# Attention splits copied by GpSimd, bias products joined, other orders, and more products of zeros

### What is the reference?

```python
q = (x @ wq + bq).reshape(B, SQ, 16, 8)          # k and v alike
scores = einsum('bqhd,bkhd->bhqk', q, k) / sqrt(8)
a = softmax(where(mask, scores, -inf))
x = layernorm(x + einsum('bhqk,bkhd->bqhd', a, v).reshape(B, SQ, 128) @ wo + bo)
...
h = gelu(einsum('td,edf->etf', x, w1) + b1)      # 8 experts, hidden width 512
out = einsum('etd,te->td', einsum('etf,efd->etd', h, w2) + b2, combine)
x = layernorm(x + out)
```

### Which lines change?

Five things change together. ScalarE writes one copy of high and one of middle instead of three and two; GpSimd copies them to the other places (`copy_high`, `copy_middle`), and the transposes wait for GpSimd. The bias of a projection is added by one product over all its tiles instead of one per tile; in layers 1 and 2 that product has 128 rows, of which all but the first are zeros. The keys ctx2 share a buffer of rests with another step. The orders of all engines and the banks are new. The products of zeros are 37 instead of 30, stand at other places, and read 256 columns of zeros twice instead of 512 once.

```diff
@@ ScalarE
                 def high(what, key):
...
                     at = 2 * HD if what == "k" else 0
-                    to = by_token(what, key)[:, :, at:at + 3 * HD].rearrange("p h (s e) -> p h s e", s=3)
-                    src = at_bank("proj", what, key)[:, 0:wide(what, key)].rearrange("p (h o e) -> p h o e", o=1, e=HD)
-                    act.copy(to, src.to_broadcast([P, wide(what, key) // HD, 3, HD])).then_inc(done["high"], 1)
+                    src = at_bank("proj", what, key)[:, 0:wide(what, key)].rearrange("p (h e) -> p h e", e=HD)
+                    act.copy(by_token(what, key)[:, :, at:at + HD], src).then_inc(done["high"], 1)
                 def middle(what, key):
...
-                    src = rest_of[what, key][:, 0:wide(what, key)].rearrange("p (h o e) -> p h o e", o=1, e=HD)
-                    act.copy(to, src.to_broadcast([P, wide(what, key) // HD, 2, HD])).then_inc(done["middle"], 1)
+                    at = HD if what == "k" else 3 * HD
+                    src = rest_of[what, key][:, 0:wide(what, key)].rearrange("p (h e) -> p h e", e=HD)
+                    act.copy(by_token(what, key)[:, :, at:at + HD], src).then_inc(done["middle"], 1)
@@ GpSimd
+                def copy_high(what, key):
+                    pool.wait_ge(done["high"], NTH["high", what, key])
+                    at = 3 * HD if what == "k" else HD
+                    src = by_token(what, key)[:, :, at - HD:at].rearrange("p h (o e) -> p h o e", o=1)
+                    to = by_token(what, key)[:, :, at:at + 2 * HD].rearrange("p h (o e) -> p h o e", o=2)
+                    pool.tensor_copy(to, src.to_broadcast([P, wide(what, key) // HD, 2, HD])).then_inc(done["copy_high"], 1)
+                def copy_middle(what, key):
+                    pool.wait_ge(done["middle"], NTH["middle", what, key])
+                    at = HD if what == "k" else 3 * HD
+                    pool.tensor_copy(by_token(what, key)[:, :, 5 * HD:6 * HD], by_token(what, key)[:, :, at:at + HD])\
+                        .then_inc(done["copy_middle"], 1)
@@ TensorE, project
-                    for t in range(wide(what, key) // P):
...
-                        pe.matmul(to, rows_in, weight(l, 1 if what == "k" else 0), start=t == 0, stop=False, skip_group_check=True)
-                        last = pe.matmul(to, one_row[:, :], bias, start=False, stop=True, skip_group_check=True)
+                    for t in range(nt):
...
+                        pe.matmul(dst[:, t * P:(t + 1) * P], rows_in, weight(l, 1 if what == "k" else 0), start=t == 0, stop=False,
+                                  skip_group_check=True)
+                    if l == 0:
...
+                        one, bias = one_row[:, :], biases[:, at:at + 1, :].to_broadcast([1, nt, P])
+                    else:
...
+                        one, bias = late_one[:, :], late_biases[:, at:at + 1, :].to_broadcast([P, nt, P])
+                    last = pe.matmul(dst[:, 0:nt * P].rearrange("p (t d) -> p t d", d=P), one, bias, start=False, stop=True,
+                                     skip_group_check=True)
@@ TensorE, turn_keys (turn_queries alike)
-                    pe.wait_ge(done["middle"], NTH["middle", "k", key])
+                    pe.wait_ge(done["copy_high"], NTH["copy_high", "k", key])
+                    pe.wait_ge(done["copy_middle"], NTH["copy_middle", "k", key])
@@ TensorE, spin
-                        pe.matmul(dst[:, :], warm[:, 0:P], warm[:, :], start=True, stop=True, skip_group_check=True)
+                        pe.matmul(dst[:, :].rearrange("p (t d) -> p t d", t=2), warm[:, 0:P],
+                                  warm[:, :].rearrange("p (o d) -> p o d", o=1).to_broadcast([P, 2, 2 * P]), start=True, stop=True, skip_group_check=True)
```

More of the change, by code:

```diff
@@ L106 @@
 PE_TEXT = """
[L107 to L125, removed]
@@ L126 @@
-h.1.3@4 h.1.2@1 logits.1@5 h.1.7@3 h.1.5@0 h.1.0@7 out.1.7@6 out.1.5@2 out.1.0@4 h.1.1@5 share_turn.1@1 h.1.6@3 b2.1@0
-h.1.4@7 out.1.1@1 out.1.6@5 out.1.4@0 out.1.2@3 out.1.3@2
+spin.6@7 spin.8@0 proj.k.ctx0@0 spin.2@1 proj.q.0@1 spin.5@2 proj.q.1@2 turn_k.ctx0.1@3 turn_q.0.0@4 turn_k.ctx0.0@5
+turn_q.0.1@6 v.ctx0@7 a.0.0@0 a.0.6@1 a.0.4@3 a.0.7@2 a.0.5@4 a.0.1@5 a.0.3@6 a.0.10@0 a.0.13@7 a.0.2@3 a.0.9@6 proj.k.ctx2@5
+v.ctx2@1 turn_q.1.1@6 turn_q.1.0@2 a.0.8@4 a.0.14@3 a.0.15@7 a.0.11@1 turn_max.0.0@0 a.0.12@4 b.0.1@3 b.0.2@7 b.0.0@0 b.0.8@1
@@ new lines @@
+b.0.3@4 a.1.6@3 a.1.4@2 a.1.14@7 a.1.0@5 turn_max.0.1@1 a.1.1@6 a.1.11@0 av.0.0@5 a.1.5@2 a.1.2@4 b.0.4@1 av.0.1 b.0.6@6
+b.0.9@2 b.0.7@1 a.1.3@3 b.0.5@0 a.1.8@4 a.1.7@7 a.1.15@6 a.1.13@2 turn_k.ctx2.1@3 a.1.9@1 a.1.10@4 av.0.2 turn_max.1.0@0
+av.0.3 a.1.12@7 b.1.1@3 b.1.3@1 b.1.2@4 turn.0@6 turn_max.1.1@2 b.1.8@0 b.1.0@5 turn_back.0@7 turn_k.ctx2.0@3 b.1.5@1 y.0@4
+av.1.0@6 b.1.7@2 b.1.4@0 b.1.9@7 av.1.1 b.1.6@5 av.1.2 turn_z.0@4 av.1.3 proj.k.self0@3 turn.1@1 v.self0@2 proj.q.2@0
+spin.2@7 turn_back.1@7 turn_k.self0.1@5 turn_k.self0.0@4 y.1@6 turn_q.2.0@3 spin.4@2 a.2.5@2 a.2.1@1 a.2.6@0 a.2.2@7 a.2.0@5
@@ new lines @@
+a.2.4@6 turn_z.1@4 a.2.3@3 a.2.7@2 proj.q.3@1 v.self1@7 proj.k.self1@5 turn_max.2.0@4 turn_q.3.0@3 spin.1@2 b.2.0@2 b.2.2@1
+b.2.3@7 turn_max.2.1@0 b.2.1@6 turn_k.self1.1@4 b.2.5@3 turn_k.self1.0@5 b.2.4@2 av.2.0@1 b.2.6@0 a.3.3@7 av.2.1 a.3.5@6
+a.3.4@4 a.3.2@3 a.3.7@5 a.3.0@2 a.3.15@0 b.2.7@7 av.2.2 a.3.1@6 av.2.3 a.3.6@4 a.3.8@5 turn.2@2 a.3.9@7 a.3.10@0 a.3.12@3
+a.3.14@1 turn_max.3.0@6 a.3.11@4 a.3.13@5 turn_back.2@0 b.3.3@2 b.3.2@6 y.2@4 b.3.7@0 b.3.1@5 b.3.0@2 b.3.6@6 b.3.4@3 b.3.5@4
+av.3.0@0 turn_max.3.1@1 turn_z.2@5 av.3.1 proj.q.4@2 b.3.9@6 b.3.10@7 b.3.12@3 b.3.15@4 b.3.13@1 turn_q.4.0@5 b.3.14@2
@@ new lines @@
+b.3.11@6 b.3.8@7 a.4.1@3 a.4.6@1 a.4.7@4 a.4.3@5 a.4.2@2 a.4.0@6 a.4.5@3 av.3.2 a.4.4@7 av.3.3 turn_max.4.0@1 spin.1@6
+turn.3@6 b.4.4@2 turn_max.4.1@5 b.4.0@4 b.4.1@7 turn_back.3@3 b.4.5@0 b.4.2@1 av.4.0@6 b.4.3@2 y.3@5 av.4.1 av.4.2 av.4.3
+turn_z.3@4 spin.1@7 turn.4@7 proj.q.5@0 spin.1@3 turn_back.4@3 spin.2@1 y.4@1 turn_q.5.0@5 spin.4@2 a.5.6@2 a.5.1@6 a.5.0@4
+turn_z.4@7 a.5.5@0 a.5.3@3 a.5.4@1 a.5.2@5 a.5.7@2 logits.0@6 h.0.6@7 h.0.2@3 h.0.0@2 h.0.4@6 out.0.2@4 turn_max.5.0@1
+out.0.0@7 b.5.0@5 b.5.4@0 b.5.1@3 turn_max.5.1@2 share_turn.0@6 out.0.4@1 b.5.5@5 av.5.0@2 b.5.2@3 av.5.1 b.5.3@6 av.5.2
@@ L128 @@
+b2.0@0 av.5.3 h.0.5@5 turn.5@3 h.0.3@6 turn_back.5@0 h.0.1@1 out.0.5@2 y.5@4 out.0.3@7 h.0.7@3 out.0.1@5 turn_z.5@0 out.0.6@6
+h.1.2@2 logits.1@4 h.1.5@1 h.1.0@7 h.1.3@3 out.1.5@5 out.0.7@0 out.1.3@6 h.1.1@4 h.1.4@2 share_turn.1@1 h.1.6@7 b2.1@3
+out.1.1@0 out.1.4@4 out.1.6@1 h.1.7@2 out.1.2@3 out.1.0@7 out.1.7@6
 """
 ACT_TEXT = """
-high.k.ctx0 high.q.0 middle.k.ctx0 middle.q.0 keep_k_even.ctx0.0 keep_k_even.ctx0.1 high.q.1 high.k.ctx2 keep_v.ctx0
-middle.q.1 keep_v.ctx2 exp.0.1 exp.0.3 exp.0.8 middle.k.ctx2 exp.0.0 exp.0.2 exp.0.4 exp.0.5 exp.0.9 exp.0.6 exp.0.7 keep_o.0
@@ L133 @@
[L133 to L137, removed]
@@ L138 @@
-exp.3.13 keep_o.3 exp.4.0 exp.4.4 exp.4.1 keep_back.3 exp.4.2 exp.4.5 exp.4.3 keep_o.4 keep_x.3 high.q.5 keep_back.4
-middle.q.5 keep_x.4 gelu.0.0 gelu.0.7 gelu.0.4 gelu.0.6 exp.5.0 exp.5.5 exp.5.4 exp.5.1 exp.5.2 gelu.0.1 exp.5.3 keep_o.5
-gelu.0.3 keep_back.5 gelu.0.2 gelu.0.5 keep_x.5 gelu.1.3 gelu.1.2 gelu.1.7 gelu.1.5 gelu.1.0 gelu.1.1 gelu.1.6 gelu.1.4
+high.k.ctx0 middle.k.ctx0 high.q.0 middle.q.0 high.q.1 keep_k_even.ctx0.1 middle.q.1 keep_k_even.ctx0.0 keep_v.ctx0
+high.k.ctx2 keep_v.ctx2 exp.0.1 exp.0.2 exp.0.8 exp.0.0 middle.k.ctx2 exp.0.3 exp.0.4 exp.0.6 exp.0.9 exp.0.7 exp.0.5
@@ new lines @@
+keep_k_even.ctx2.1 keep_o.0 exp.1.1 exp.1.3 exp.1.2 exp.1.8 keep_back.0 exp.1.0 keep_k_even.ctx2.0 exp.1.5 exp.1.7 exp.1.4
+exp.1.9 exp.1.6 keep_x.0 keep_o.1 high.k.self0 middle.k.self0 keep_v.self0 high.q.2 keep_back.1 middle.q.2
+keep_k_even.self0.1 keep_k_even.self0.0 keep_x.1 high.q.3 keep_v.self1 middle.q.3 high.k.self1 exp.2.0 middle.k.self1 exp.2.2
+exp.2.3 exp.2.1 keep_k_even.self1.1 exp.2.5 keep_k_even.self1.0 exp.2.4 exp.2.6 exp.2.7 keep_o.2 keep_back.2 exp.3.3 exp.3.2
+exp.3.7 exp.3.1 exp.3.0 exp.3.6 exp.3.4 exp.3.5 keep_x.2 high.q.4 exp.3.9 middle.q.4 exp.3.10 exp.3.12 exp.3.13 exp.3.15
@@ L141 @@
+exp.3.14 exp.3.11 exp.3.8 keep_o.3 exp.4.4 exp.4.0 exp.4.1 exp.4.5 keep_back.3 exp.4.2 exp.4.3 keep_o.4 keep_x.3 high.q.5
+keep_back.4 middle.q.5 keep_x.4 gelu.0.6 gelu.0.2 gelu.0.0 gelu.0.4 exp.5.0 exp.5.1 exp.5.4 exp.5.5 exp.5.2 exp.5.3 keep_o.5
+gelu.0.5 keep_back.5 gelu.0.3 gelu.0.1 gelu.0.7 keep_x.5 gelu.1.2 gelu.1.5 gelu.1.0 gelu.1.3 gelu.1.1 gelu.1.4 gelu.1.6
+gelu.1.7
 """
 DVE_TEXT = """
-rest.k.ctx0 rest.q.0 low.k.ctx0 low.q.0 keep_k_odd.ctx0.0 keep_k_odd.ctx0.1 keep_q.0.0 keep_q.0.1 max.0.12 max.0.2 max.0.7
@@ L145 @@
[L145 to L159, removed]
@@ L160 @@
-acc.1.0 acc.1.1 acc.1.6 acc.1.4 acc.1.2 acc.1.3 stats_out.1 last.1
+rest.k.ctx0 low.k.ctx0 rest.q.0 low.q.0 keep_k_odd.ctx0.1 rest.q.1 keep_q.0.0 keep_k_odd.ctx0.0 keep_q.0.1 low.q.1 max.0.0
```

(48 more changed lines are left out.)

29 lines of the change are left out of this document (15 added, 14 removed).

### Where does the old version spend its time?

One profiled execution on the slowest core, in us unless ns is written; L12 is line 12 of the kernel. 1 busy time (PEld: TensorE's weight loads), 2 busy tenths in 40 slices (PEclk: granted clock), 3 DMA queues, 4 the chain that ended last, 5 costly groups with the idle time before them and its releaser, 6 DMA issues.

```text
span 147.5 us, 3661 instructions; the slowest of 8 cores (143.9 to 147.5 us)
## 1 busy us (share of the span) xinstructions
PE 135.2 (92%) x1392; PEld 101.0 (68%) x1392; DVE 89.0 (60%) x276; ACT 82.5 (56%) x197; POOL 33.6 (23%) x79
## 2 busy tenths in 40 slices
...
PEclk9999965999999999999999999999999599888997
...
DMA packets 4803, 6.99 MB, mean 47 GB/s; under 512 B 937, under 2 KB 2481, under 8 KB 4786
## 3 DMA queue, kind: packets, MB, share of 16 engines
...
HBM read 6.63 MB, written 0.13 MB: 46 GB/s over the span
## 4 chain that ended last, share of the span: by engine, by line
PE 60%; DVE 15%; issue 11%; ACT 10%; POOL 2%; POOLq 0%; ACTq 0%; DVEq 0%
PE bank L1061 11%; DVE neg_max L723 8%; PE bank L1038 6%; PE bank L1117 6%; PE bank L933 5%; PE bank L1125 4%; PE bank L932 4%; PE bank L1007 4%; PE bank L1141 4%; ACT probs L492 4%; PE bank L980 3%; PE bank L992 2%; PE bank L950 2%; PE bank L1042 2%; PE bank L966 2%
## 5 line engine op out<-in xcount | busy, mean ns | idle before, releaser
L723 DVE TENSOR_REDUCE neg_max<-bank 128x2 f32<-128x308 f32 (+2 forms) x72 | 34.8, 541 | 4.0 <-PE bank L1007 3.1
L492 ACT ACTIVATE probs<-bank 128x512 f32<-128x512 f32 x48 | 26.3, 608 | 10.2 <-PE bank L1038 6.3
L625 POOL TENSOR_TENSOR rstd<-var_eps,minus_half 128x1 f32<-128x1 f32 (+1 forms) x6 | 3.6, 607 | 65.0 <-DVE var_eps L787 65.0
L1117 PE MATMUL bank<-x_t,w 128*128 128x128 f32 x128 | 17.3, 291 | 0.0
L1117 PEld LDWEIGHTS bank<-x_t,w 128*128 128x128 f32 x128 | 16.2, 204 | 0.4 <-issue 0.3
L524 ACT ACTIVATE long_q_tok<-bank,cols 128x128 f32<-128x128 f32 x32 | 9.1, 373 | 7.2 <-PE bank L1117 7.2
L1141 PE MATMUL bank<-warm 128*128 128x512 bf16 x30 | 10.2, 469 | 1.2 <-DVE warm L663 1.2
L1061 PE MATMUL bank<-probs,v_ctx 128*32 128x256 f32 (+1 forms) x128 | 8.7, 346 | 2.4 <-ACT probs L492 1.6
L1007 PE MATMUL bank<-k_ctx,q_a 128*128 128x308 bf16 x48 | 9.6, 302 | 0.4 <-DVE q_a L714 0.3
L1038 PE MATMUL bank<-q_b,k_self 128*128 128x128 bf16 x96 | 9.4, 219 | 0.3 <-DVE q_b L741 0.2
L1125 PE MATMUL bank<-w,long_q_tok 128*128 128x128 f32 x64 | 9.4, 302 | 0.0
(11 more groups left out here) (166 smaller groups left out, 259.4 us busy)
## 6 DMA issues: line engine op xcount, KB each, us to landing
...
rows<-in_rows SPq DMA_DIRECT2D x1, 704.0 KB, 10.2
...
```

What stands on the lines that cost most here:

```text
L492: act.activation(to, at_bank("b", u, n)[:, 0:cols_of], ACT.Exp, scale=SCALE).then_inc(done["exp"], 1)
L723: dve.tensor_reduce(neg_max[u][:, t, heads[0]:heads[-1] + 1], src, AX.X, ALU.max, negate=True)\
L1117: last = pe.matmul(dst[:, c * P:(c + 1) * P], w1[:, e, c * P:(c + 1) * P], x_t[NL][:, P * t:P * (t + 1)], start=True, stop=True)
```

### How fast was the old version?

| | value |
|---|---|
| time, median of 3 | 147.82 us |
| profiled execution, its own time | 149.24 us |
| its span (slowest core, 7) | 147.5 us |
| spans of the 8 cores | 143.9 to 147.5 us |
| mean granted clock, core 0 / core 7 | 0.988 / 0.945 |
| TensorE busy | 135.2 us (92%) |
| VectorE / ScalarE / GpSimd busy | 89.0 / 82.5 / 33.6 us |
| products of zeros | 30, 10.2 us |
| share of the chain that ended last: TensorE / VectorE / issue / ScalarE / GpSimd | 60 / 15 / 11 / 10 / 2% |
| bias products (L933) in that chain | 5% |

### Did it help?

The edit saved 5.1% of the run time.

The changed kernel takes 140.29 us, the median of 4 runs (140.14 to 140.52), against 147.8 us before; the ratio is 0.9492 with a 95% interval of 0.9476 to 0.9509. Timed once more later, it took 140.33 us. That is 7.5 us less, where 3.2 us were forecast.

What follows compares the result with a forecast made beforehand. The prediction took a chain mostly through TensorE, with every projection on it, to bound the kernel. Its sum was 147.8 - 2.2 - 1.6 + 0.2 + 0.4 = 144.6 us, 8 times in 10 between 142.3 and 146.8 us.

Steps and rivals of the forecast that it cites:

- The joined bias products: Projections throughout: six wide ones save about 2.8 us and four narrow ones about 0.8 us; 2.2 us counted at the end.
- the cut for time beside the path: Projections: only 2.2 us of the bias products' saving counted at the end, since VectorE's maxima hold parts of the stages.
- the late dips: Clock falling to half late in the kernel on the slowest core; probably stays, nothing certain counted.
- The early dip: Clock falling to half around 18 to 26 us on the slowest core; products in gaps may avoid it, nothing certain counted.
- The copies on GpSimd: At the start, self0 and queries 4 and 5: shorter wait for the split saves 1.6 us; GpSimd's copies cost 0.2 us.
- charged 0.4 us: Seven more products of zeros cost up to 0.22 us each, most falling into gaps; 0.4 us charged in all.
- The way to the other side: Mid-kernel: new orders and GpSimd dependences move gaps, TensorE loses clock, ending near 148.8 us; slower by over 0.2%: chance 0.10.

### Why was the prediction right in direction and wrong in size?

The main cause of the measured outcome is the joined bias products together with two table loads of ScalarE that the new order saves. Put into the kernel before, these two alone took it from 147.8 to 141.1 us, 6.7 of the 7.5 us: the loads out gave 145.6 us, and the joined products on top the other 4.5 us. The prediction named the first and cut it short, left the second out of its sum, and gave the clock nothing.

- **The joined bias products: the saving was read rightly, and the cut for time beside the path was wrong.** The prediction counted 3.6 us of TensorE time and let 2.2 us reach the end, since VectorE's maxima would hold parts of the stages. A projection over two tiles was to fall from 1.46 to 0.9 us, or to 1.1 us in layer 0. In the chain that of the keys self0 fell from 1.66 (0.42 + 0.41 + 0.42 + 0.41) to 1.09 us (0.64 + 0.45), and that of queries 0 from 1.48 to 1.06 us, so each saving came within 0.1 us of the forecast. But joined on top of the loads taken out, the products brought 4.5 us, and 3.7 us between cores at full clock, which is the whole of the 3.6 us and not 60% of it. In the new orders putting them apart cost 2.7 us between cores at full clock. Why the two orders differ stays open.
- **The two table loads were not in the sum at all.** The change's new order of ScalarE moves one GELU from between the last unit's exponentials to behind them. The rows for it (two loads of 1.28 us and 1.1 us of GELU on the chain of core 0 at 108.9 to 112.6 us) stood in the trace of the kernel before and were not read. Taken out of the kernel before alone, the loads brought 2.2 us. The Trainium skill, "ScalarE: Activation LUTs", section "Table sets: the hidden batching unit", says to batch the calls by set, which is what the new order does. Its section "What ACT_TABLE_LOAD costs" gives about 1283 ns for a load and about 1380 ns of draining; the trace agrees with the first (1.28 us), and shows no drain: the exponentials ended at 108.83, the load began at 108.85 and the GELU at 110.14 us.
- **The clock was counted as nothing, on the ground that the late dips would stay.** The one behind the loads went with them: over 112 to 120 us core 0 had 0.79 before and 1.0 with the loads out. The later one of the slowest core, at 126 to 136 us, was the level of 0.81 on four cores of that run, which comes and goes from execution to execution. In the kernel with joined products alone, the gap of 1.61 us that the loads make cost four cores of one run the clock and four not; those that lost it took 1.6 us longer from the gap to their end. So a good part of the 2.2 us of the loads is clock. The early dip that the prediction read at 18 to 26 us went too, and the last 0.8 of the 7.5 us most likely goes with it: the kernel with joined products and without the loads is as fast as the changed one between cores at full clock (137.8 and 137.7 us on average), and its two slowest cores were at half clock between 20 and 28 us. The Trainium skill, "TensorE: Matmul & The Clock Gate", section "HAM oscillation — how this bites in real kernels", describes falls of the clock behind waits of TensorE; the trace agrees in that the granted clock of core 0 before was 1.0 up to an idle stretch of 1.61 us and 0.52 over 114 to 116 us, right behind it.
- **The copies on GpSimd were counted as 1.6 us less 0.2 us, for a shorter wait; the wait did not get shorter, and they brought 0.7 us by the clock.** ScalarE's copies did become as short as forecast (0.80 to 0.37 and 0.62 to 0.40 us). But GpSimd's copies were priced at 0.37 us for 256 elements, where that of a projection over two tiles writes 512 and takes 0.61 us, and its second copy starts when ScalarE's ends. At queries 5 it takes 0.42 us against VectorE's 0.29 us beside it, and the transposes begin 2.91 us behind the start of the copy that feeds the projection, against 2.88 us with ScalarE writing everything. The kernel with ScalarE writing everything took 141.0 us, 0.7 us more, and no more on cores at full clock (137.3 to 137.7 us); four of its eight cores fell to half clock between 20 and 28 us, where the changed kernel keeps 1.0. How the shorter copies keep the clock there isn't shown.
- **The products of zeros were charged 0.4 us.** No cost shows: without seven of them the kernel took 140.2 and 140.3 us in the runs whose cores kept the clock, as with them. Without all sixteen behind the start it took 142.9 us, and the clock fell to 0.50 at 96 to 100 us. But nine of the sixteen were there before, so this 2.6 us is not the change's own; what the seven more are worth stays open.
- **The way to the other side did not come.** It held that the new orders would open gaps and cost the clock in the middle, to end near 148.8 us. Such a gap is there, and products of zeros stand in it: without them the clock fell in the middle, at 94 to 104 us, and the kernel still took 142.9 us.

The chances were right in giving most weight to faster; the range of 142.3 to 146.8 us was not, as it rested on a sum without the loads and the clock.
